# Reordering the work of one software-pipelined step on four engines, and spreading a serial statistics chain over six steps

## The diff under test

The calls in the step loops of ACT, POOL, DVE and PE are put in another order. On ACT the signs of a unit come first in the step, the mids one step later, and one square is made in each step. On POOL the gather moves from the end of a block's last step to the start of the next block's first step, and the squares are added one a step, the third in the step after that gather. On DVE `round_lower` moves from the end of a step to the next one. On PE `take_lower_off` moves behind the transposes. `group_scale` and its neighbours are split into single operations and laid over the steps 21 to 26 of an image (before 25 to 27). In the tail, after the last image's first layer, one unit a step is begun; before, the first four came two a step.

```diff
--- before.py
+++ after.py
@@ -68,17 +68,16 @@
 STEPS = NB * NT
 MEAN_AT = 7
 TOTAL = STEPS * (NI + 1)
-SCALE_AT = 27
-MEANS_FREE = 9
+LAST_STAT = 20
+MEANS_FREE = 7
 BLOCKS = NB * NI
-SQUARES = {1: (0,), 2: (1,), 3: (2, 3)}
 
 
 def unit_step(q, i):
 
     if q < NI - 1:
         return STEPS * (q + 1) + 8 + 2 * i
-    return STEPS * NI + (8 + i // 2 if i < KC else 6 + i)
+    return STEPS * NI + 8 + i
 
 
 def product_step(q, u, m):
@@ -87,7 +86,7 @@
         return STEPS * (q + 1) + 9 + 2 * KC * (u + 1) + m // 2 * 2
     if q < NI - 1:
         return STEPS * NI + 8 + m // 4
-    return STEPS * NI + 10 + KC * u + m // 2
+    return STEPS * NI + 9 + KC * (u + 1) + m // 2
 
 
 def by_step(entries):
@@ -106,8 +105,8 @@
 def stat_step(p, n):
 
     if p == 1:
-        return n * (SCALE_AT - 3) // (NB * KC)
-    return STEPS * (p - 1) + SCALE_AT - 2 - NB * KC + n
+        return n * (LAST_STAT + 1) // (NB * KC)
+    return STEPS * (p - 1) + LAST_STAT + 1 - NB * KC + n
 
 
 STATS = by_step((stat_step(p, n), (p, n)) for p in range(1, NI) for n in range(NB * KC))
@@ -432,20 +431,22 @@
             pool.wait_ge(dve_setup, 3)
             for step in range(TOTAL):
                 g, t = step // NT, step % NT
+                for q, i in UNITS.get(step, []):
+                    if i == 0:
+                        pack(q, i)
+                if 0 < g <= BLOCKS and t == 0:
+                    gather(g - 1)
+                if 0 < g < BLOCKS and t == 1:
+                    add_squares(g, 3)
                 if g + 1 < BLOCKS:
+                    if t >= 2:
+                        add_squares(g + 1, t - 1)
                     low(g + 1, t)
                 for q, i in UNITS.get(step + 1, []):
-                    pack(q, i)
+                    if i:
+                        pack(q, i)
                 for q, i in UNITS.get(step, []):
                     add_bias(q, i)
-                if g + 1 < BLOCKS:
-                    if t == NT - 2:
-                        add_squares(g + 1, 1)
-                    if t == NT - 1:
-                        add_squares(g + 1, 2)
-                        add_squares(g + 1, 3)
-                if g < BLOCKS and t == NT - 1:
-                    gather(g)
 
 
         @block.scalar
@@ -488,10 +489,7 @@
 
             def square(g, k):
 
-                if k >= 2:
-                    act.wait_ge(acc, 3 * g + 1)
-                else:
-                    at_least(act, acc, 3 * g)
+                at_least(act, acc, 3 * g + (1 if k >= 2 else k - 1))
                 a.activation(sq_ring[:, k % 2], X[:, slot(g), k, block_px(g)], ACT.Square,
                              bias=aff_q[:, slot(g), 1, k:k + 1],
                              scale=aff_q[:, slot(g), 0, k:k + 1]).then_inc(sq_ok, 1)
@@ -547,21 +545,24 @@
             for step in range(TOTAL):
                 g, t = step // NT, step % NT
                 p, s = step // STEPS, step % STEPS
+                for q, i in UNITS.get(step + 1, []):
+                    if i:
+                        signs(q, i)
                 if g + 1 < BLOCKS:
                     norm_chunk(g + 1, t)
                     high(g + 1, t)
-                if p + 1 < NI and s == SCALE_AT:
-                    root_of_variance(p + 1)
-                for q, i in UNITS.get(step - 1, []):
+                for q, i in UNITS.get(step - 2, []):
                     mids(q, i, 1)
                     mids(q, i, 0)
-                for q, i in UNITS.get(step + 1, []):
-                    signs(q, i)
                 if returned(step + 1):
                     g_again(*returned(step + 1))
                 if g + 1 < BLOCKS:
-                    for k in SQUARES.get(t, ()):
-                        square(g + 1, k)
+                    square(g + 1, t)
+                for q, i in UNITS.get(step + 1, []):
+                    if i == 0:
+                        signs(q, i)
+                if p + 1 < NI and s == LAST_STAT + 4:
+                    root_of_variance(p + 1)
                 if p + 1 < NI and s == STEPS - NT - 1:
                     act.wait_ge(stat, (p + 1) * STAT_STEPS + 9)
 
...
@@ -649,8 +650,12 @@
                 dve.wait_ge(stat_mm, 2 * p + 1)
                 v.tensor_copy(gm[:], dwp[0][:, 0:KC])
                 v.tensor_tensor(dev[:], mv[:, :, 0], dwp[0][:, 0:KC], ALU.subtract).then_inc(stat, 1)
-                dve.wait_ge(stat, n + 2)
+
+            def group_square(p):
+                dve.wait_ge(stat, p * STAT_STEPS + 2)
                 v.tensor_tensor(dev2[:], dev[:], dev[:], ALU.mult).then_inc(stat_own, 1)
+
+            def group_second(p):
                 dve.wait_ge(stat_own, 4 * p + 1)
                 v.tensor_tensor(spread[:], dev2[:], mv[:, :, 1], ALU.add).then_inc(stat, 1)
 
...
             diagonals()
             for step in range(TOTAL):
                 g, t = step // NT, step % NT
                 p, s = step // STEPS, step % STEPS
-                more = p + 1 < NI
+                after = s - LAST_STAT if p + 1 < NI else 0
+                if after == 1:
+                    group_means(p + 1)
+                if after == 3:
+                    group_spread(p + 1)
+                if after == 4:
+                    group_variance(p + 1)
+                if after == 5:
+                    root_inverse(p + 1)
+                if after == 6:
+                    norm_scale(p + 1)
                 for q, u, m in PRODUCTS.get(step - 1, []):
                     finish(q, u, m)
-                if more and s == SCALE_AT:
-                    group_variance(p + 1)
+                for q, i in UNITS.get(step - 1, []):
+                    round_lower(q, i)
+                if after == 3:
+                    group_square(p + 1)
+                if after == 5:
+                    root_quotient(p + 1)
+                if after == 6:
+                    norm_shift(p + 1)
                 if g < BLOCKS:
                     if t == NT - 1:
                         take_norm(g)
                     top(g, t)
                 if p and s == MEAN_AT:
                     stream_mean(p - 1)
+                if after == 5:
+                    root_refined(p + 1)
                 if returned(step):
                     keep(*returned(step))
-                if more and s == SCALE_AT - 1:
-                    group_spread(p + 1)
+                if after == 3:
+                    group_second(p + 1)
+                if after == 6:
+                    norm_scaled(p + 1)
                 if g < BLOCKS:
                     where(g, t)
-                if more and s == SCALE_AT:
-                    group_scale(p + 1)
                 if returned(step):
                     residual(*returned(step))
+                if after == 5:
+                    root_halved(p + 1)
                 if g < BLOCKS and t == NT - 1:
                     choose(g)
                 if p and s == MEAN_AT - 1:
                     stream_sum(p - 1)
-                for q, i in UNITS.get(step, []):
-                    round_lower(q, i)
-                if more and s == SCALE_AT - 2:
-                    group_means(p + 1)
                 for p_n, n in STATS.get(step, []):
                     chunk_stats(p_n, n)
 
@@ -922,22 +959,21 @@
                     products(g, t, range(KC // 2))
                     if t == NT - 1:
                         norms(g)
-                if more and s == SCALE_AT:
-                    spreads(p + 1)
-                if g < BLOCKS:
                     products(g, t, range(KC // 2, KC))
                 if p and s == MEAN_AT:
                     stream_mean(p - 1)
+                if returned(step):
+                    transpose_back(*returned(step))
                 for q, i in UNITS.get(step - 1, []):
                     take_lower_off(q, i)
-                if more and s == SCALE_AT - 1:
-                    means(p + 1)
-                if returned(step):
-                    transpose_back(*returned(step))
                 for q, i in UNITS.get(step, []):
                     depthwise(q, i)
                 for q, u, m in PRODUCTS.get(step, []):
                     pointwise(q, u, m)
+                if after == 2:
+                    means(p + 1)
+                if after == 3:
+                    spreads(p + 1)
 
 
 def kernel(**inputs):
```

More of the change, by code:

```diff
@@ L659, in group_variance, with root_inverse, root_quotient, root_refined @@
                 v.tensor_scalar(var[:], dwp[0][:, KC:2 * KC], GN_EPS, None, ALU.add).then_inc(stat, 1)
[L661 to L664, removed]
+            def root_inverse(p):
+                dve.wait_ge(stat, p * STAT_STEPS + 4)
                 dve.wait_ge(stat_root, p + 1)
                 v.reciprocal(quot[:], root[:]).then_inc(stat_own, 1)
+            def root_quotient(p):
                 dve.wait_ge(stat_own, 4 * p + 2)
                 v.tensor_tensor(quot[:], var[:], quot[:], ALU.mult).then_inc(stat, 1)
-                dve.wait_ge(stat, n + 5)
+            def root_refined(p):
```

(28 more changed lines are left out.)

## The program it belongs to

```python
# layer 0
v = group_norm(x, 32 groups)                      # per image
sim = (v / |v|) . (dict / |dict|)                  # 512 dictionary rows, per pixel
index, apm = argmin and min over rows of (1 - sim) * 0.5
x = x + where(apm < 0.625, dict[index], v)
# layer 1
s = sign(group_norm(x))
d = sign(batchnorm(depthwise_3x3(s, sign(w_dw))))
x = x + batchnorm(d @ sign(w_pw))
```

## Where the time went without the edit

| | |
|---|---|
| time, median of 3 runs | 2941.36 us (2940.15 to 2942.06) |
| profiled execution, its time | 2941.12 us |
| its span | 2939.2 us |
| PE busy | 2691.5 us (92%) |
| DVE busy | 2569.7 us (87%) |
| ACT busy | 2199.7 us (75%) |
| POOL busy | 2198.5 us (75%) |
| granted TensorE clock | 0.99 of full |
| DMA | 182 GB/s on average |
| ACT before `mid` (L532), waiting for DVE | 355.4 us |
| ACT before `mid` (L532), released by the other path | 188.3 us |
| POOL before `plane` (L410, L414), waiting for ACT | 318.2 and 116.8 us |
| PE before the depthwise (L891), waiting for POOL | 73.7 us |
| ACT before `root` (L471), waiting for DVE | 69.3 us |

### One profiled run, no edit

How to read it: one execution, slowest core, us unless ns; L and a number is a source line. 1 busy time by engine, 2 the same in 40 slices (tenths; PEclk the granted TensorE clock), 3 DMA queues, 4 the chain that set the end, 5 groups by cost and what they waited for, 6 DMA issues and landing times.

```text
span 2939.2 us, 44280 instructions
## 1 busy us (share of the span) xinstructions
PE 2691.5 (92%) x13695; PEld 1374.2 (47%) x13936; DVE 2569.7 (87%) x5355; ACT 2199.7 (75%) x3234; POOL 2198.5 (75%) x2189
## 2 busy tenths in 40 slices
PE   2888999999999999999999999999999999999989
PEld 1444444444445444444444444444444444444443
DVE  7897989989898898989989898898998989897775
ACT  3677787787777777777777878778788777778755
POOL 3777787787777877777787777778778777778754
PEclk9999999999999999999999999999999999999999
DMA  7442564555555555465455556556555555544333
GB/s 285 155 134 86 188 217 169 192 206 176 190 193 199 176 195 196 172 215 185 174 203 194 184 178 209 180 180 218 176 190 203 181 182 199 200 164 166 108 115 143
DMA packets 249276, 534.59 MB, mean 182 GB/s; under 512 B 22721, under 2 KB 22721, under 8 KB 249026
## 3 DMA queue, kind: packets, MB, share of 16 engines
q1 hardware_dynamic: 208082, 397.50, 38.5%
q0 software_dynamic: 40960, 134.25, 14.2%
HBM read 397.45 MB, written 135.27 MB: 181 GB/s over the span
## 4 chain that ended last, share of the span: by engine, by line
POOL 21%; ACT 21%; DVE 19%; PE 17%; issue 12%; another core or an unknown queue 7%; DMA 2%; SPq 0%; DVEq 0%; POOLq 0%; ACTq 0%
PE dwp L891 9%; POOL rows L422 7%; POOL g_lo L391 7%; ACT g_ring L478 4%; ACT sq_ring L495 4%; ACT g_hi L485 4%; ACT g_sel L502 4%; POOL plane L414 3%; POOL X L400 3%; ACT halves L520 3%; DVE lower L733 3%; DVE X L726 2%; DVE back L718 2%; DVE X L742 2%
## 5 line engine op out<-in xcount | busy, mean ns | idle before, releaser
L849 PE MATMUL sim<-dT_hi,g_hi 128*128 128x512 f16 x2048 | 780.0, 381 | 16.6 <-DVE top_at L696 11.0
L850 PE MATMUL sim<-dT_lo,g_hi 128*128 128x512 f16 x2048 | 779.5, 381 | 0.0
L851 PE MATMUL sim<-dT_hi,g_lo 128*128 128x512 f16 x2048 | 778.5, 380 | 0.0
L391 POOL TENSOR_TENSOR g_lo<-g_ring,g_hi 128x512 f16<-128x512 f32 x512 | 592.8, 1159 | 72.1 <-ACT g_hi L485 69.5
L891 PE MATMUL dwp<-plane,diag 128*128 128x512 bf16 x2304 | 563.2, 390 | 75.4 <-POOL plane L414 73.7
L422 POOL DMA_INDIRECT rows<-table,row_at x512 | 492.4, 962 | 176.0 <-issue 97.2
L908 PE MATMUL pwp<-mid,pw 128*128 128x512 fp8e4 x2048 | 483.8, 379 | 2.0 <-ACT mid L532 1.1
L532 ACT ACTIVATE mid<-lower,bn_b,bn_i 128x512 fp8e4<-128x512 bf16 x256 | 208.2, 813 | 355.5 <-DVE lower L733 355.4
L478 ACT ACTIVATE g_ring<-X,aff_g 128x512 f32<-128x512 f32 x512 | 410.7, 802 | 63.5 <-DVE aff_q L681 35.0
L691 DVE MAX8 tops<-sim 128x8 f32<-128x512 f32 x512 | 353.8, 691 | 100.4 <-PE sim L851 100.0
L485 ACT ACTIVATE g_hi<-X,aff_g 128x512 f16<-128x512 f32 x512 | 410.4, 802 | 10.3 <-PE sim L851 10.3
(11 more groups left out here) (93 smaller groups left out, 3369.2 us busy)
## 6 DMA issues: line engine op xcount, KB each, us to landing
x_next<-in_x SPq DMA_DIRECT2D x480, 256.0 KB, 5.5
X<-in_x SPq DMA_DIRECT2D x96, 1024.0 KB, 7.2
out<-X SPq DMA_DIRECT2D x96, 1024.0 KB, 5.7
X<-in_x SPq DMA_DIRECT2D x64, 512.0 KB, 5.3
out<-X SPq DMA_DIRECT2D x64, 512.0 KB, 3.2
rows<-table,row_at POOLq DMA_INDIRECT x512, 5.7
rows<-in_L_conv_negative_dict SPq DMA_DIRECT2D x1, 1024.0 KB, 6.0
X<-in_L_conv_w_pw SPq DMA_DIRECT2D x1, 1024.0 KB, 7.8
```

What stands on the lines that cost most here:

```text
L391: pool.tensor_tensor(g_lo[:, g % 2, k], g_ring[:, k % 2], g_hi[:, g % 2, k], ALU.subtract).then_inc(lo_ok, 1)
L849: t_.matmul(sim[t % 2][:], g_h, dT_hi[:, k], start=(k == 0), stop=False)
L850: t_.matmul(sim[t % 2][:], g_h, dT_lo[:, k], start=False, stop=False)
L851: last = t_.matmul(sim[t % 2][:], g_l, dT_hi[:, k], start=False, stop=(k == KC - 1))
```

## On the chip

Run time went down by 2.8%.

The changed kernel takes 2856.3 us (median of 4 runs, 2855.29 to 2860.53) beside 2940.76 us of the kernel before (2939.57 to 2942.06, 4 runs). The ratio is 0.972, 95% interval 0.9705 to 0.9734: 84 us faster.

A forecast was written before the change was run, and what follows sets the result against it. TensorE was taken as nearest limit, 165.0 of 175 us, with a loop through all engines adding 1.3 us a block. Sum: 2941 - 75 (middle) - 10 (the rest), about 2856 us, range 2805 to 2935.

The forecast's parts named there:

- The loop: Through all engines, per block: waits in it make a block 21.9 us with TensorE busy 20.6, 1.3 us missing.
- The choice: On DVE: two 128x4 operations, held up by POOL's tensor work, lose about 1.8 us with POOL idle.
- The start of the gathers: On POOL: gathers wait for DVE's best-row work alone and start about 1.8, up to 2.5 us, earlier.
- The third square: On POOL: now between gather and pack, it costs 1.35 us against the gain.
- The size of the middle: Net gain of 0.5 to 1.1 us a block, over 120 blocks 60 to 130 us; 75 went into the sum.
- The chain: Scale computation: cut in pieces, it takes perhaps 1 us of stall an image away, 15 us in all.
- The tail: After the last image's first layer: work stays the same; one unit a step costs or gives at most 3 us.
- The strongest way to the other side: DVE's choice stays slow under other POOL work, the 1.35 us square is paid in full: 2983 us; slower had chance 0.13.

## Afterwards

### Why the forecast time came true, and which of its terms did not

The main cause of the measured gain is ACT's new order: signs first in the step, mids one step later. With that alone, in the kernel before, the time fell from 2943.08 to 2817.93 us, 125 us; with signs and mids put back in the changed kernel, 71 of the 84 us were lost. The rest of the change without that order is 15 us faster than the kernel before; beside it, it loses 38 us of what ACT's order gives.

The forecast was 2856 us and the time is 2856.3 us, but that agreement is in part luck: the loop gained more than forecast, and the chain, the tail and the first image missed in the other direction. The sum also took 10 us for chain and tail together, where its own terms (15 us, and 3 us either way) give 12 to 18 us.

**The loop.** Forecast: the kernel is held by a loop (signs, pack, squares, choice on DVE, gathers, subtraction, pack, depthwise, products, next choice), 1.3 us a block over TensorE's own 20.6 us. Right. The period of a plain block fell from 21.52 to 20.59 us, and TensorE's wait before the depthwise from 75.4 to 17.5 us. The chain of work that ended last was shared by POOL, ACT, DVE and PE (21, 21, 19 and 17%) before, and is 67% PE's after.

**The choice.** Forecast: two 128x4 operations are held up by POOL's tensor work and lose 1.8 us once POOL is idle. Right: the time from the best row to the end of the choice went from 2.92 to 1.14 us. With two POOL additions laid over the choice again it grew to 2.58 us and the kernel took 2972.12 us; about 1.0 of the 1.4 us by which the gathers started later was the additions' own time on POOL, so the cost of the hold-up alone was not isolated. The Trainium skill, page "SBUF — State Buffer", section "Who interferes with whom", says that a VectorE instruction with two SBUF inputs contends with a GpSimd instruction that reads SBUF. The trace agrees: the held operations take two inputs from SBUF (0.915 and 1.191 us in place of 0.16), and POOL's operations beside them read SBUF. But an operation with one input was held as well: `kept`, which turns `taken` into a bf16 mask, took 0.897 us at the median where a POOL addition ran over it. In the kernel before it took 0.170 us, as it mostly fell between two operations of POOL; in three blocks it fell under one and took 1.13 to 1.18 us.

**The start of the gathers.** Forecast: up to 2.5 us earlier. Measured: 2.80 us, 1.78 from the choice and 1.02 from POOL, which came 1.30 us behind the choice before and 0.28 us after. The second part stands by itself: with ACT's order put back POOL came 1.34 us behind a choice that was as short as in the changed kernel, and the kernel took 2927.64 us. The cause there is that the signs stand behind mids that wait for TensorE's subtraction (323.9 us in all in that run), so that the pack ahead of the gathers comes late.

**The third square.** Forecast: 1.35 us more between gathers and pack. Measured 1.23 us (from 4.81 to 6.04 us). It cost nothing in the changed kernel, as 0.99 us of slack remained before the depthwise; without it, with ACT's order alone, the slack was 1.48 us and the period the same 20.59 us, that of TensorE. The forecast had no term for the piece from the depthwise to the next best row, which fell from 7.55 to 7.33 us. It stays at 7.54 us with ACT's order alone and is 7.33 us with ACT's order put back, so it goes with the other engines' orders.

**The size of the middle.** Forecast: 0.5 to 1.1 us a block, 60 to 130 us, 75 taken. The 15 images with a second layer took 108 us less: 79 us in the 89 blocks without the chain, and 29 us in the two blocks of each image that hold it. At 0.89 us a plain block (a mean) 120 blocks make 107 us, so the term was taken too low by 32 us, inside its own bounds. A part of the 29 us is the clock: in ten images of the kernel before, the granted clock fell to half for 3.4 us behind the stall at the chain, and in the changed kernel's middle never after 270 us. Nine matmuls of the depthwise took 3.68 us there in place of 2.14, so this is worth about 15 us in all, an estimate.

**The chain.** Forecast: in pieces it saves 1 us an image, 15 us in all. This step failed. Beyond two plain blocks, the two blocks with the chain took 3.4 us an image before (about 1.0 of it the lower clock) and 3.3 us in pieces, so next to nothing was saved; in one piece, under the new order, they took 2.0 us. With the chain back in one piece the changed kernel took 2816.48 us, 40 us less. One of the operations on DVE, the product of `var` and `quot`, fell behind the gathers, where POOL runs four tensor operations without a gap: it took 3.99 us at the median, and 0.16 us with the chain in one piece. Of the 45 us between the two profiled executions 30 lie in the 15 images. The other 15 us lie in the first image, where the statistics of the next one are pressed into 21 steps (24 in the kernel before, 25 with the chain in one piece). That the held product carries the 30 us is argued from the traces: the run moved the chain's other operations too.

**The tail.** Forecast: one unit a step costs or gives 3 us at most. It cost 15 us (109.1 to 124.3 us from the last choice to the end), and not by the units a step. The rounding on DVE was put behind the two finishes of the step; where the first layer is over this closes a loop of products, finishes, rounding, subtraction and depthwise, 5.53 us a unit in place of 3.91. With the rounding ahead of the finishes there, and nothing else changed, a unit took 3.90 us, the tail 104.6 us and the kernel 2834.57 us.

**The first image.** The forecast had no term for it. It took 12.5 us longer. In the run with the chain in one piece it took 122.0 us, so the new places of the chain and the statistics account for it; which of the two stays open. A part goes through the clock: 20.5 us of this image ran at half the clock, and none in the kernel before or with the chain in one piece. That costs at most 10 us, an estimate.

The strongest way to the other side, a choice that stays slow under other POOL work, did not come about in the changed kernel; the run that made it so by force, with two POOL additions over the choice, was slower than the kernel before by 1.0%.

### What to carry to other kernels

When several engines each run a fixed program in order, look for work that waits for another engine and stands ahead of work that others wait for; here the mids stood ahead of the signs, and moving them a step later was worth 125 us. An order that is good in the steady state is to be checked again where the steady state ends: the same order on DVE was harmless while TensorE had other products to do and cost 1.6 us a unit in the tail. When a serial chain is cut into pieces, look at what each piece lands beside: here one landed under work that held it for 4 us.

### What the runs showed of the hardware that was not expected

A small DVE operation with two inputs in SBUF was held beyond one POOL instruction: 4.49 us from 1340.28, across four tensor operations of POOL that followed each other without a gap, in place of 0.16 us. In the choice, the hold-up ended with one POOL operation each time. Not only operations with two inputs are held: `kept`, a TENSOR_SCALAR on 128x4 values from SBUF to SBUF, took 0.897 us at the median under POOL additions, and 0.170 us else. Why POOL let DVE in between two operations there and not here was not tried.

The granted TensorE clock fell behind a stall that one serial chain made. The kernel before, first the 3.4 us ahead of such a fall and then the 3.4 us of it (TensorE's clock is the number behind POOL's busy time, as a share of full speed):

```profile
1222.70:1226.10 3.40, 1.34 (x9) 0.68 (x7) 3.23 (x11) 1.61 (x3) 1.61 (x3) 1.00 0.00 0
1226.10:1229.50 3.40, 3.40 (x10) 1.19 (x8) 3.40 (x8) 2.02 (x3) 2.79 (x3) 0.50 0.49 123
```

TensorE was busy for 1.34 of 3.40 us, and then ran the next 3.4 us at 1.2 GHz and not at 2.4 GHz. Ten images of the kernel before have such a stretch.

The granted clock of the first image differed between kernels that compute the same. The windows view of 80 to 150 us, and of its part to 92.8 us; the changed kernel and then the one with the chain in one piece:

```profile
80.00:150.00 70.00, 59.17 (x281) 29.69 (x280) 56.46 (x133) 45.85 (x64) 48.60 (x44) 0.90 0.47 151
80.00:92.80 12.80, 9.88 (x46) 4.22 (x44) 8.69 (x21) 5.91 (x9) 10.41 (x10) 1.00 0.57 184
```

```profile
80.00:150.00 70.00, 61.01 (x321) 30.47 (x319) 63.42 (x148) 48.60 (x69) 56.56 (x52) 1.00 0.52 165
80.00:92.80 12.80, 11.60 (x60) 5.39 (x58) 10.15 (x22) 5.90 (x9) 11.07 (x10) 1.00 0.57 185
```

A mean of 0.90 means that part of the stretch ran at 1.2 GHz and the rest at 2.4 GHz; the engine did less work in it (281 matmuls against 321). At its start the gaps came first: up to 92.8 us both ran at full clock, and the changed kernel had done 46 matmuls against 60. How much of the later gaps the lower clock made in its turn, these runs don't tell.
